# First attention of a fused two-block kernel: P V in quadrants by head, scores in two rounds of 32-row tiles, key layout halved, normalised rows on GpSimd

## The edit

P V becomes thirty-two matmuls on 64x64 tiles of TensorE, one for each head and sequence, without the zero blocks; even and odd heads go to two neighbouring banks of PSUM, which rotate with the steps between the banks of the query and key products. The scores become sixteen matmuls on tiles of 32 rows against a `kbd` of two heads, in two rounds: the first ahead of P V, the second behind it. GpSimd builds `kbd` with half the elements in one instruction instead of two. The normalised rows `xhat` move from VectorE to GpSimd, behind the residual; in the loop they read their own copy of the input, loaded once more by DMA into the freed half of the key buffer. VectorE's reciprocal and multiplication read the two banks.

```diff
@@ -72,7 +72,7 @@
     c[:, C_IOTA:C_IOTA + P] = p[None, :]
     c[:, C_HEAD:C_HEAD + 8] = p[:, None] // 16 == np.arange(8)[None, :]
     c[:, C_PICK:C_PICK + 8] = p[:, None] == 16 * np.arange(8)[None, :]
-    c[:, C_QUAD:C_QUAD + 4] = (p % S)[:, None] // HD0 == np.arange(4)[None, :]
+    c[:, C_QUAD:C_QUAD + 2] = (p % 32)[:, None] // HD0 == np.arange(2)[None, :]
     c[:, C_P] = p
     for j in range(16):
         c[p % 32 == j, C_SUM + j] = P
...
@@ -225,7 +225,8 @@
         h_hi, h_lo = (w[:, :].rearrange("p (n c t) -> p n c t", n=2, c=DC) for w in (g.pair_hi, g.pair_lo))
         qT = m.sb("a0_qT", [P, 2, DC, T2])
         kT = m.sb("a0_kT", [P, 2, DC, T2])
-        kbd = m.sb("a0_kbd", [P, DC, 4, P])
+        kbds = m.sb("a0_kbd", [P, DC * 4 * P])
+        kbd = kbds[:, 0:DC * 2 * P].rearrange("p (c j q) -> p c j q", c=DC, j=2)
         late = m.sb("a0_late", [P, 4 * D * VB])
         pr = m.sb("a0_p", [P, VB, H, S])
         mx = m.sb("a0_mx", [P, H])
...
@@ -259,11 +260,14 @@
         jobs = [(tab, k, c, n) for n, (tab, k, _) in enumerate(parts) for c in range(DC)]
         jobs += [(g.sh_1, None, c, 4) for c in range(DC)]
         FIRST = 2 * DC
-        b_q, b_k, b_vx = (m.ps("a0_b" + n, 4 * P) for n in ("q", "k", "vx"))
+        BK = 4 * P
+        b_vx = m.ps("a0_bvx", BK)
         b_s = m.ps("a0_bs", H * S)
-        b_pt = m.ps("a0_bpt", 4 * P)
-        b_o, b_pj = m.ps("a0_bo", 4 * P), m.ps("a0_bpj", 2 * D)
-        m_bank = [b_k, b_q]
+        b_pt = m.ps("a0_bpt", BK)
+        b_qok = m.ps("a0_bqok", 3 * BK)
+        b_q, b_o, b_k = (b_qok[:, n * BK:(n + 1) * BK] for n in range(3))
+        b_pj = m.ps("a0_bpj", 2 * D)
+        m_bank = [b_k, b_vx]
         table_at = [bank[:, 0:P] for bank in (b_pt, b_o, b_q, b_k)]
         table_at += [b_pt[:, n * P:(n + 1) * P] for n in range(4)] + [b_pj[:, n * P:(n + 1) * P] for n in range(2)]
 
...
@@ -283,6 +287,13 @@
         g.first_o, g.first_res = s["o"], s["res"]
 
         FEW = 4
+
+        FIRST_AGAIN = 12
+        again = [kbds[:, DC * 2 * P + q * D:DC * 2 * P + (q + 1) * D] for q in range(2)]
+
+        def o_banks(i, turn):
+            first = turn % 2 if not isinstance(i, int) or i < NT else 0
+            return b_qok[:, first * BK:(first + 2) * BK].rearrange("p (r m) -> p r m", r=2)[:, :, 0:H // 2 * HV]
 
         def sync(sp):
             AHEAD = 14
...
@@ -333,9 +344,17 @@
             sp.wait_ge(s["own_lo"], 2)
             sp.wait_ge(s["vb_mm"], 1)
             sp.dma_start(w2[:, :, :], a["fc2_0_w"]).then_inc(s["w_in"], 16)
-            with sp.Fori(1, NT - AHEAD + 1) as t:
-                load_x(t + AHEAD - 1)
-                load_gates(t)
+            def load_again(t, q):
+                sp.wait_ge(s["xhat"], t - 1)
+                sp.dma_start(again[q], a["x"][t]).then_inc(s["x_again"], 16)
+            sp.wait_ge(s["hidden"], 8)
+            load_again(FIRST_AGAIN, 0)
+            with sp.Fori(0, (NT - AHEAD) // 2) as u:
+                for n in range(2):
+                    t = 2 * u + n + 1
+                    load_x(t + AHEAD - 1)
+                    load_gates(t)
+                    load_again(t + FIRST_AGAIN, (n + 1) % 2)
             with sp.Fori(NT - AHEAD + 1, LAST) as t:
                 load_gates(t)
             for n in range(3):
...
@@ -466,6 +485,23 @@
                     pool.wait_ge(s["p2"], i - 6)
                     nc.gpsimd.tensor_tensor(g.X[:, i - 7, :], g.X[:, i - 7, :], tmp1[:, :], ALU.add)\
                         .then_inc(s["res"], 1)
+                if has(4):
+                    pool.wait_ge(s["rstd"], i + 5)
+                    if has(2):
+                        pool.wait_ge(s["xT"], i + 3)
+                    q = turn % 2
+                    if isinstance(i, int):
+                        if i + 4 < 2 * FEW:
+                            pool.wait_ge(s["in_x0" if i + 4 < FEW else "in_x1"], 16)
+                        else:
+                            pool.wait_ge(s["x_in"], 16 * (i + 5 - 2 * FEW))
+                        x = g.X[:, i + 4, :]
+                    else:
+                        pool.wait_ge(s["x_again"], 16 * (i - FIRST_AGAIN + 5))
+                        x = again[q]
+                    pool.sem_inc(s["pool_held"], 1)
+                    nc.gpsimd.tensor_scalar(xhat[q][:, :], x, mv[q][:, 0:1], rstd[q][:, 0:1],
+                                            ALU.subtract, ALU.mult).then_inc(s["xhat"], 1)
                 if has(2):
                     at = slice(turn % 2 * P, (turn % 2 + 1) * P)
                     pair = (turn + 2) // 2 % 2
...
@@ -487,12 +523,10 @@
                     if has(-2):
                         pool.wait_ge(s["s"], i - 1)
                     toks = slice((turn - 1) % 2 * P, ((turn - 1) % 2 + 1) * P)
-                    for c in range(DC):
-                        last = nc.gpsimd.tensor_tensor(
-                            kbd[:, c, :, :],
-                            kT[:, (turn - 1) // 2 % 2, c, toks].unsqueeze(1).to_broadcast([P, 4, P]),
-                            g.cst[:, C_QUAD:C_QUAD + 4].unsqueeze(2).to_broadcast([P, 4, P]), ALU.mult)
-                    last.then_inc(s["kbd"], 1)
+                    nc.gpsimd.tensor_tensor(
+                        kbd, kT[:, (turn - 1) // 2 % 2, :, toks].unsqueeze(2).to_broadcast([P, DC, 2, P]),
+                        g.cst[:, C_QUAD:C_QUAD + 2].unsqueeze(1).unsqueeze(3).to_broadcast([P, DC, 2, P]),
+                        ALU.mult).then_inc(s["kbd"], 1)
                 if isinstance(i, int) and i in (NT - 4, NT):
                     n = 0 if i < NT else 1
                     pool.wait_ge(ms["eps"], n + 1)
...
@@ -547,13 +581,6 @@
                     else:
                         dve.wait_ge(s["x_in"], 16 * (i + 6 - 2 * FEW))
                     nc.vector.bn_stats(st[:, :], g.X[:, i + 5, :]).then_inc(s["stats"], 1)
-                if has(4):
-                    dve.wait_ge(s["rstd"], i + 5)
-                    if has(2):
-                        dve.wait_ge(s["xT"], i + 3)
-                    q = turn % 2
-                    nc.vector.tensor_scalar(xhat[q][:, :], g.X[:, i + 4, :], mv[q][:, 0:1], rstd[q][:, 0:1],
-                                            ALU.subtract, ALU.mult).then_inc(s["xhat"], 1)
                 if has(5):
                     if has(3):
                         dve.wait_ge(s["xhat"], i + 4)
...
@@ -580,14 +607,16 @@
                                             o_hi[:, :, :].bitcast(F32), ALU.subtract).then_inc(s["o_lo"], 1)
                 if has(-5):
                     dve.wait_ge(s["o"], i - 4)
-                    heads = b_o[:, 0:H * HV].rearrange("p (h d) -> p h d", d=HV)
-                    nc.vector.reciprocal(rs[:, :], heads[:, :, HD0]).then_inc(s["recip"], 1)
+                    heads = o_banks(i, turn).rearrange("p r (j d) -> p r j d", d=HV)
+                    nc.vector.reciprocal(rs[:, :].rearrange("p (r j) -> p r j", r=2), heads[:, :, :, HD0])\
+                        .then_inc(s["recip"], 1)
                     dve.wait_ge(s["recip"], i - 4)
                     if has(-6):
                         dve.wait_ge(s["oT"], i - 5)
-                    nc.vector.tensor_tensor(o_sb[:, :].rearrange("p (h d) -> p h d", h=H), heads[:, :, 0:HD0],
-                                            rs[:, :].unsqueeze(2).to_broadcast([P, H, HD0]), ALU.mult)\
-                        .then_inc(s["normed"], 1)
+                    nc.vector.tensor_tensor(o_sb[:, :].rearrange("p (j r d) -> p r j d", r=2, d=HD0),
+                                            heads[:, :, :, 0:HD0],
+                                            rs[:, :].rearrange("p (r j) -> p r j", r=2).unsqueeze(3)
+                                            .to_broadcast([P, 2, H // 2, HD0]), ALU.mult).then_inc(s["normed"], 1)
                 if has(-2):
                     dve.wait_ge(s["s"], i - 1)
                     scores = b_s[:, :].rearrange("p (h k) -> p h k", h=H)
...
@@ -727,35 +756,52 @@
                         last = nc.tensor.transpose(b_pj[:, D + c * P:D + (c + 1) * P],
                                                    o_sb[:, c * P:(c + 1) * P], ident)
                     last.then_inc(s["oT"], 1)
-                if has(-5):
-                    if has(-6):
-                        pe.wait_ge(s["normed"], i - 5)
-                    pe.wait_ge(s["pT_out"], 2 * (i - 4))
-                    if isinstance(i, int) and i == 5:
-                        pe.wait_ge(s["gate_out"], 1)
-                    for j in range(H // 2):
-                        for b in range(2):
-                            toks = slice(b * S, (b + 1) * S)
-                            last = nc.tensor.matmul(b_o[toks, 2 * j * HV:2 * (j + 1) * HV],
-                                                    PT[:, (turn - 5) % 2, j, toks],
-                                                    g.vm[:, (turn - 5) % VB, b, j, :], start=True, stop=True)
-                    last.then_inc(s["o"], 1)
```

(58 more changed lines are left out.)

## The program it belongs to

```python
# x (128, 64, 256) float32, cond (128, 256), mask (128, 64)
def block0(x, c, padding_mask, ...):          # H = 16 heads of HD = 16
    mod = silu(c) @ ada_w.T + ada_b
    shift_msa, scale_msa, gate_msa, shift_mlp, scale_mlp, gate_mlp = split(mod, 6, axis=1)
    h = layernorm(x) * (1 + scale_msa) + shift_msa
    q, k, v = heads(h @ qkv_w.T + qkv_b)
    attn = einsum('bhnd,bhmd->bhnm', q, k) * HD ** -0.5
    attn = softmax(where(mask, attn, -1e9), axis=-1)
    out = einsum('bhnm,bhmd->bhnd', attn, v)
    x = x + gate_msa * (out @ proj_w.T + proj_b)
    h = layernorm(x) * (1 + scale_mlp) + shift_mlp
    return x + gate_mlp * (gelu(h @ fc1_w.T + fc1_b) @ fc2_w.T + fc2_b)
# block1: a second attention (16 heads of 64) and eight experts with top-k routing; untouched by the change
```

## Baseline

| what | before |
|---|---|
| median of 3 executions (lowest, highest) | 2399.29 us (2397.38 to 2401.17) |
| profiled execution, its span | 2398.07 us, 2396.3 us |
| TensorE matmul busy | 2285.2 us, 95%, 24944 instructions |
| VectorE busy | 1980.9 us, 83% |
| ScalarE busy | 1473.0 us, 61% |
| GpSimd busy | 1025.1 us, 43% |
| from 300 to 400 us: PE, DVE, ACT, POOL busy | 100.00, 94.14, 90.64, 84.93 us |

### Profiler output for the unedited kernel

How to read it: one execution, slowest core, us unless ns; L and a number is a source line. 1 busy time by engine, 2 the same in 40 slices (tenths; PEclk the granted TensorE clock), 3 DMA queues, 4 the chain that set the end, 5 groups by cost and what they waited for, 6 DMA issues and landing times. The chain is left out here.

```text
span 2396.3 us, 67249 instructions
## 1 busy us (share of the span) xinstructions
PE 2285.2 (95%) x24944; PEld 2023.7 (84%) x24944; DVE 1980.9 (83%) x3843; ACT 1473.0 (61%) x2915; POOL 1025.1 (43%) x939
## 2 busy tenths in 40 slices
PE   7999999999999899999999999999999926999998
PEld 6888888799999788888888888888888825999997
DVE  8999999776676789999999999999999867777763
ACT  6999998766676455555555555555555554556553
POOL 5888888300000143434343434343434303455544
PEclk9999999999999999999999999999999957999999
DMA  4111110110110100000000000000000022333423
GB/s 148 43 41 40 43 39 27 48 34 27 27 33 22 38 15 14 18 13 18 13 18 13 18 13 18 13 18 13 18 13 18 16 65 86 85 94 85 95 56 36
DMA packets 78721, 89.23 MB, mean 37 GB/s; under 512 B 18480, under 2 KB 72496, under 8 KB 76080
## 3 DMA queue, kind: packets, MB, share of 16 engines
q1 hardware_dynamic: 66352, 71.10, 9.6%
q0 software_dynamic: 12288, 17.05, 4.2%
HBM read 62.42 MB, written 25.69 MB: 37 GB/s over the span
## 5 line engine op out<-in xcount | busy, mean ns | idle before, releaser
L1289 POOL TENSOR_TENSOR a_rq<-a_vq,minus_half 128x8 f32<-128x8 f32 x256 | 417.5, 1640 | 97.5 <-DVE a_vq L1313 97.5
L1232 ACT ACTIVATE a_sq<-a_bqk 128x512 f32<-128x512 f32 x256 | 152.8, 597 | 404.5 <-PE a_bqk L132 402.0
L1284 POOL TENSOR_TENSOR a_rstd<-a_veps,minus_half 128x1 f32<-128x1 f32 x63 | 34.8, 552 | 564.5 <-DVE a_veps L1360 564.5
L130 PE MATMUL a_bqk<-wqk_hi,a_h_lo 128*128 128x512 f32 x512 | 207.5, 405 | 3.3 <-DVE a_h_lo L1329 3.3
L132 PE MATMUL a_bqk<-wqk_hi,a_h_hi 128*128 128x512 f32 x512 | 200.9, 392 | 0.0
L131 PE MATMUL a_bqk<-wqk_lo,a_h_hi 128*128 128x512 f32 x512 | 200.8, 392 | 0.0
L1305 DVE TENSOR_TENSOR a_qk<-a_bqk,a_rq 128x512 f32<-128x512 f32 x256 | 175.7, 687 | 29.7 <-POOL a_rq L1289 29.6
L1297 DVE TENSOR_REDUCE a_ss<-a_sq 128x8 f32<-128x512 f32 x256 | 173.7, 679 | 2.8 <-ACT a_sq L1232 1.0
L2072 ACT ACTIVATE e_u<-e_bu,e_b 128x512 f32<-128x512 f32 x128 | 88.3, 690 | 141.6 <-PE e_bu L132 140.4
L2212 DVE TENSOR_TENSOR e_u_lo<-e_u,e_u_hi 128x512 fp32r<-128x512 f32 x124 | 85.7, 691 | 100.0 <-ACT e_u_hi L2077 99.2
L130 PE MATMUL a_bb<-w_parts,a_o_lo 128*128 128x256 f32 x512 | 161.2, 315 | 0.5 <-DVE a_o_lo L1403 0.5
(11 more groups left out here) (384 smaller groups left out, 7998.7 us busy)
## 6 DMA issues: line engine op xcount, KB each, us to landing
a_qk<-gates_of_rows SPq DMA_DIRECT2D x32, 256.0 KB, 4.2
tokens<-a_xs SPq DMA_DIRECT2D x64, 128.0 KB, 1.8
out<-a_xs SPq DMA_DIRECT2D x64, 128.0 KB, 1.7
e_w<-in_fc1s SPq DMA_DIRECT2D x8, 1024.0 KB, 5.7
e_w<-in_fc2s SPq DMA_DIRECT2D x8, 1024.0 KB, 4.8
a_gate<-gates_of_rows SPq DMA_DIRECT2D x122, 64.0 KB, 2.5
X<-in_x SPq DMA_DIRECT2D x56, 128.0 KB, 2.1
wst<-in_qkv_w SPq DMA_DIRECT2D x16, 128.0 KB, 2.5
```

Source lines behind the costliest of these rows:

```text
L130: tensor.matmul(to, w_lo, x_hi, start=start, stop=False)
L1232: nc.scalar.activation(sq[:, n * BK:(n + 1) * BK], b_qk[:, n * BK:(n + 1) * BK], ACT.Square).then_inc(s["sq"], 1)
L1289: nc.gpsimd.tensor_tensor(rq[:, 8 * n:8 * n + 8], vq[:, 8 * n:8 * n + 8], g.mhalf[:, 0:8], ALU.pow).then_inc(s["rq"], 1)
```

## Forecast, written ahead of the run

TensorE, issued almost without a gap at 6.29 us a tile in the first attention, was taken as the bound. Waits of 0.15 and 0.1 us less 0.1 us returned, over about 58 tiles, gave +9 us: 2408 us, between 2384 and 2425.

## Measured

Run time went up by 1.8%.

The kernel after takes 2443.31 us (2441.80 to 2445.44), the one before 2398.34 us (2396.70 to 2401.17) in the same session: ratio 1.0184, 95% interval 1.0172 to 1.0196, 45 us slower.

What follows compares the result with a forecast made beforehand.

Steps and rivals of the forecast that it cites:

- TensorE's own work on the scores would not change: First attention, TensorE: scores stream the same columns, four tiles at a time in each round, so stay near 1.09 us.
- P V half a microsecond later costs 0.1 us a tile, through ScalarE's late copies and GpSimd's adds: First attention: half the scores run ahead of P V; ScalarE's late copies start GpSimd's adds later, another 0.1 us.
- GpSimd's chain with the normalised rows makes TensorE wait 0.15 us a tile: First attention, ahead of the row transposes: GpSimd's chain takes 3.47 us, TensorE arrives after 3.31 us, waiting some 0.15 us.
- the 0.73 us assumed: Normalised rows on GpSimd, behind the residual: priced like its other 256-column operations, at 0.73 us.
- 3.31 us until TensorE reaches the transposes: First attention: time from a step's first GpSimd add until TensorE reaches the row transposes, 3.31 us.
- P V in quadrants is 0.7 to 1.1 us and may return 0.1 us: First attention, TensorE: P V as 64 records takes 0.7 to 1.1 us, from 1.06 us; shortening may return some 0.1 us.

## Looking back

### Why the prediction was wrong

The direction was right and the size was not: 2408 us with a range to 2425 us against 2443.3 us. The main cause is the split of the first attention's scores into two rounds of 32-row tiles around P V. Put alone into the kernel before, with the key layout that it needs, it gives 2439.3 us against 2398.0 us, 41 of the 45 us lost, with a period of 6.951 us a tile against 6.343 us.

Where a tile's time goes on TensorE, in us from start to start, averaged over the steps between 150 and 400 us:

| stretch | before | after | rounds alone | quadrants alone | quadrants, 64-row scores split |
|---|---|---|---|---|---|
| scores and P V | 2.09 | 2.25 | 2.25 | 1.99 | 1.96 |
| probability transposes to row transposes | 0.49 | 0.79 | 0.74 | 0.50 | 0.91 |
| row transposes to query or key product | 0.14 | 0.19 | 0.19 | 0.15 | 0.20 |
| output projection and value product | 1.40 | 1.49 | 1.50 | 1.48 | 1.50 |
| output transposes to what follows | 0.31 | 0.37 | 0.37 | 0.44 | 0.37 |
| the rest | 1.92 | 1.92 | 1.93 | 1.92 | 1.91 |

- **TensorE's own work on the scores would not change.** This step failed. The columns streamed are the same, but scores and P V together take 2.25 us by starts (0.60 + 1.05 + 0.60), 2.09 us before. The same split on 64-row tiles, with P V on 64x64 tiles too, took 1.96 us, no more than without a split, and 2427.8 us in all; the 32-row form of it, with P V in quadrants, the rows on VectorE and half the key layout, took 2438.9 us. So the 32-row form cost 11 us: 0.29 us a tile of TensorE's own, of which 0.12 us were time that it would otherwise have waited for the copy of V. P V itself, with the same 64 records, takes 0.90 us between 64-row rounds and 1.05 us between 32-row rounds, so half of the 0.29 us comes with the neighbouring tile shape. This agrees with the Trainium skill, "TensorEngine Tiling (Array Packing)", section "Tiling Modes": changing the tiling mode drains TensorE. Whether the other half comes from that too or from the doubled number of score records isn't separated.
- **P V half a microsecond later costs 0.1 us a tile, through ScalarE's late copies and GpSimd's adds.** This step failed too, and it holds the largest part of the loss. The lateness was right (0.60 us), the route and the size were not. ScalarE can copy V only when P V is done, because the copy writes the one of four `vm` buffers that this P V reads; it takes 1.10 us, and the next row transposes write into the bank it copies from. Before, the whole of the scores (1.03 us) and four transposes (0.49 us) ran between P V and the row transposes and hid that copy with 0.25 us to spare. With half of the scores moved ahead, 0.60 us and the four transposes are left, which is too little, and TensorE waits: 0.74 to 0.84 us from the probability transposes to the row transposes instead of 0.49 us. The lateness runs on through ScalarE: it empties the same bank again into `hT`, the scaled and shifted rows, ahead of the value product. That now ends 0.06 us before the value product starts, where it was 0.18 us, and the projection and the value product together take 0.09 us longer on average. With quadrants in both kernels, splitting the 64-row scores around P V took the time from 2406.4 us to 2427.8 us, although TensorE's own work stayed at 1.96 us.
- **GpSimd's chain with the normalised rows makes TensorE wait 0.15 us a tile.** This step, which carried the forecast, named a wait that exists and sets nothing. The rows take 1.23 us on GpSimd, not the 0.73 us assumed. Yet with the rows back on VectorE the period was 6.971 us against 6.976 us, and the time 2438.9 us against 2443.3 us: the copy of V ends at almost the same moment and releases the same transposes. The forecast overlooked that second releaser. Its 3.31 us until TensorE reaches the transposes also rest on one step of 6.29 us between two GpSimd adds, where the period over all steps was 6.343 us.
- **P V in quadrants is 0.7 to 1.1 us and may return 0.1 us.** The range held, the return did not come: 1.05 us in the kernel after against 1.06 us before. Alone, the quadrants gave 2406.4 us, 8 us slower than before. There P V took 0.96 us on average, but it writes into banks that ScalarE has just emptied and starts 0.44 us instead of 0.31 us behind the transposes ahead of it, and the value product waits for ScalarE, 0.07 us more. With the rounds in place the quadrants made no difference: 2438.9 us with them against 2439.3 us without, rows on VectorE in both.
- **Putting the order back does not bring it back.** With both rounds behind P V the row transposes no longer wait, but the second round waits for the first: 1.45 us for the scores, and 2439.4 us in all. With the rows on VectorE as well the kernel took 2435.2 us. The split has a price on either side of P V, 0.25 us of waiting between rounds or 0.25 to 0.35 us of exposed copy, and this is why each single repair moved the time by only 4 us.

Per tile the sum for the kernel after is 0.16 us of TensorE's own, 0.30 us at the row transposes, 0.05 us behind them, 0.09 us at the projection and the value product and 0.06 us ahead of the first round: 0.66 us, against 0.633 us over all 63 steps. What the 0.05 us and the 0.06 us wait for stays open. How much of the 0.30 us would be left with the copy of V in another bank than the row transposes, or with a fifth `vm` buffer so that the copy needn't wait for P V, wasn't tried.

### What to carry to other kernels

Before moving work of the bounding engine ahead of a product, look what that work was hiding behind it: here the scores covered the copy that frees a bank, and half of them did not. The rows of the kernel before already show that the copy had 0.25 us to spare, while the move takes 0.43 us of scores away from it. When two releasers alternate in the waits of one instruction, removing one can give nothing, as it did here; price both. Splitting small matmuls into rounds on other tile shapes streams the same columns, and here still cost 0.16 us a tile around P V, or 0.4 us behind it.

### What the runs showed of the hardware

- Rounds on 32-row tiles: sixteen records of 128 columns on 32-row tiles take 0.60 us a round, and 1.20 us for two, where sixteen of 256 columns on 64-row tiles take 1.03 us. With 64x64 tiles throughout, the two halves and P V between them take 0.49, 0.90 and 0.57 us, the same 1.96 us as unsplit. The 64 records of P V on 64x64 tiles take 0.90 to 0.96 us when scores on 64x64 tiles follow them and 1.05 us when a 32-row round does.
- Small matmuls on quadrants: 64 records of 17 columns start 14 to 16 ns apart (0.90 and 1.05 us), and the 64 records of 64 columns of the second attention take 1.16 us to their end against 1.12 us. Halving the columns from 34 to 17 while doubling the records gave 0.01 us beside 32-row scores and 0.10 us on average beside 64-row ones.
- GpSimd takes 1.23 us for the subtraction and multiplication of 256 columns with two values per row, VectorE 0.53 us on average in the kernel before and up to 0.80 us in the others, though GpSimd's addition of two 256-column operands takes 0.73 us. The Trainium skill, "GPSIMD Engine Reference", in its table of which engine to choose, puts operations with one input near line rate; these rows differ, and the measurement decides.
